# Two transformer blocks on one core: the order of the heads in the products that give the row maxima

### What is the reference?

```python
# first attention: the keys 51 to 255 are masked out (307 stay), Q and K are rotated
scores = jnp.einsum('bhqd,bhkd->bhqk', Q, K) / np.sqrt(hd)
probs = jax.nn.softmax(scores, axis=-1)
out = jnp.einsum('bhqk,bhkd->bhqd', probs, V)
# second attention
scores = jnp.einsum('bhqd,bhkd->bhqk', q, k) / jnp.sqrt(Hd)
weights = jax.nn.softmax(scores, axis=-1)
out = jnp.einsum('bhqk,bhkd->bhqd', weights, v)
```

### Which lines change?

The maxima products of a sequence take another order. Before, unit n is head n // 4 and query tile n % 4: four units of one head, then four of the next. Now eight units are the four tiles of two neighbouring heads in turns, the odd head first. In the first attention the number of units in a round is even: 4, 6, 6 in turns for 5, 5, 6. In the second it stays at four. TensorE and VectorE both take head and tile from the new function; the units read, write and compute what they did.

```diff
-            units = maxima(64 * b + lead + 64 * r // rounds, 64 * b + lead + 64 * (r + 1) // rounds)
+            units = maxima(64 * b + lead + 2 * (32 * r // rounds), 64 * b + lead + 2 * (32 * (r + 1) // rounds))
             before = [("pv", (b * rounds + r - 1) // rounds, (r - 1) % rounds)] if b or r else []
             plan += [("score", b, 4 * r)] + units[0:1] + side[0] + [("score", b, 4 * r + 1)] + units[1:2] + side[1]
             plan += [("score", b, 4 * r + 2)] + units[2:3] + before + [("score", b, 4 * r + 3)] + units[3:4] + side[2] + units[4:]
...
+def max_unit(n):
+
+    h = 2 * (n // 8) + 1 - n % 2
+    return h, n // 2 % NT
...
@@ VectorE
                     if kind == "max":
                         n = 64 * b + j
-                        h, qt, par = j // NT, j % NT, b % 2
+                        (h, qt), par = max_unit(j), b % 2
...
@@ TensorE
                     if kind == "max":
                         n = 64 * b + j
-                        h, qt = j // NT, j % NT
+                        h, qt = max_unit(j)
```

### Where does the old version spend its time?

How to read it: one execution, slowest core, us unless ns; L and a number is a source line. 1 busy time by engine, 2 the same in 40 slices (tenths; PEclk the granted TensorE clock), 3 DMA queues, 4 the chain that set the end, 5 groups by cost and what they waited for, 6 DMA issues and landing times.

```text
span 1396.4 us, 16190 instructions
## 1 busy us (share of the span) xinstructions
PE 1248.0 (89%) x5968; PEld 779.7 (56%) x5968; DVE 819.4 (59%) x1690; ACT 478.7 (34%) x866; POOL 179.3 (13%) x121
## 2 busy tenths in 40 slices
PE   5689988998958899999999999679899999889996
PEld 1243343444436677777777777533344443358885
DVE  3465575655766665564655646547576868644444
ACT  0024444545422222222222222112464646653221
POOL 5421131201021010110100100240001010110000
PEclk9668999978568999999999999866898999999999
DMA  6631323231013010110100000071434345000000
GB/s 216 89 62 41 68 41 58 57 46 38 1 37 115 1 38 1 38 37 1 37 1 1 0 1 0 1 138 41 89 52 92 62 89 121 21 1 1 16 16 31
DMA packets 36686, 62.69 MB, mean 45 GB/s; under 512 B 8160, under 2 KB 18432, under 8 KB 35200
## 3 DMA queue, kind: packets, MB, share of 16 engines
q1 hardware_dynamic: 36608, 61.67, 19.6%
HBM read 44.19 MB, written 17.46 MB: 44 GB/s over the span
## 4 chain that ended last, share of the span: by engine, by line
PE 71%; DVE 13%; DMA 5%; SPq 3%; POOL 3%; ACT 2%; issue 2%; DVEq 0%; POOLq 0%; ACTq 0%
PE bank L1247 22%; PE bank L1257 13%; PE bank L1194 8%; PE bank L1209 8%; PE bank L1134 6%; PE bank L1175 4%; DMA ks<-park 4%; DVE mx L937 3%; PE bank L1289 3%; SPq L467 2%; PE bank L1159 2%; PE bank L1238 2%; DMA park<-st_lo 1%; PE bank L1219 1%; DVE stats L727 1%
## 5 line engine op out<-in xcount | busy, mean ns | idle before, releaser
L937 DVE TENSOR_REDUCE mx<-bank 128x1 f32<-128x307 f32 (+1 forms) x512 | 271.7, 576 | 103.7 <-PE bank L1175 102.4
L636 ACT ACTIVATE probs<-bank 128x512 f32<-128x512 f32 (+1 forms) x448 | 247.9, 593 | 194.8 <-PE bank L1194 191.8
L1175 PE MATMUL bank<-ks,qs 48*128 48x308 f32 (+1 forms) x512 | 191.7, 455 | 40.3 <-DMA ks<-park 23.1
L1194 PE MATMUL bank<-qs,ks 64*128 64x512 f32 (+1 forms) x448 | 181.8, 513 | 18.6 <-ACT probs L636 18.6
L677 ACT ACTIVATE silu<-bank 128x512 f32<-128x512 f32 x96 | 57.4, 598 | 340.7 <-PE bank L1247 340.7
L1194 PEld LDWEIGHTS bank<-qs,ks 64*128 64x128 f32 (+1 forms) x448 | 69.5, 188 | 186.8 <-ACT probs L636 118.9
L1002 DVE TENSOR_TENSOR prod<-bank,silu 128x512 f32<-128x512 f32 x96 | 66.4, 692 | 175.7 <-PE bank L1289 175.5
L1247 PE MATMUL bank<-x_th,m_hi 128*128 128x512 f32 x384 | 153.4, 400 | 0.0
L1247 PE MATMUL bank<-x_th,m_lo 128*128 128x512 f32 x384 | 152.4, 397 | 0.0
L1247 PE MATMUL bank<-x_tl,m_hi 128*128 128x512 f32 x384 | 151.0, 393 | 0.0
L1175 PEld LDWEIGHTS bank<-ks,qs 48*128 48x128 f32 x512 | 98.7, 213 | 84.5 <-DVE mx L937 44.3
(11 more groups left out here) (171 smaller groups left out, 1741.1 us busy)
## 6 DMA issues: line engine op xcount, KB each, us to landing
qs<-park SPq DMA_DIRECT2D x96, 128.0 KB, 4.3
m_raw<-in_moe SPq DMA_DIRECT2D x8, 1152.0 KB, 5.2
park<-st_hi SPq DMA_DIRECT2D x24, 256.0 KB, 2.0
park<-st_lo SPq DMA_DIRECT2D x24, 256.0 KB, 2.3
ks<-park SPq DMA_DIRECT2D x48, 128.0 KB, 7.1
ks<-park SPq DMA_DIRECT2D x48, 76.8 KB, 6.1
f_raw<-in_ffn SPq DMA_DIRECT2D x1, 3072.0 KB, 10.4
x_t<-in_x_t SPq DMA_DIRECT2D x4, 512.0 KB, 8.0
```

Source lines behind the costliest of these rows:

```text
L636: nc.scalar.activation(probs[0:n, s % P_RING, :], score_b[s % SCORE_N][0:n, :], ACT.Exp, scale=HD ** -0.5).then_inc(L.exp_done, 1)
L937: V.reduce_max(mx[:, par, qt, h:h + 1], max_b[n % MAX_N][:, first:], AX).then_inc(L.max_done, 1)
L1175: mm(max_b[n % MAX_N][:, first:], qs[b % 2][rows, h // 2, qt * P:(qt + 1) * P], ks[b % 2][rows, h // 2, first:], start=True, stop=True).th ...
L1194: mm(score_b[s % SCORE_N][0:n, :], ks[b % 2][rows, h // 2, at:at + n], qs[b % 2][rows, h // 2, :], start=True, stop=True).then_inc(L.score ...
```

### How long did it take before?

| | |
|---|---|
| median of three runs | 1398.12 us |
| span of the profiled execution | 1396.4 us (its page gives no other time of its own) |
| TensorE busy (records of matmuls) | 1248.0 us, 89% |
| VectorE busy | 819.4 us, 59% |
| ScalarE busy | 478.7 us, 34% |
| VectorE maxima reductions, line 937 | 271.7 us, x512; 683 ns each with 512 columns |
| ScalarE exponentials, line 636 | 247.9 us, x448 |
| TensorE maxima products, line 1175 | 191.7 us, x512, 455 ns |
| TensorE score products, line 1194 | 181.8 us, x448, 513 ns |
| TensorE P.V products, line 1209 | 134.1 us, x896 |

### What was predicted before the run?

The prediction took TensorE's own stream to bound the kernel in both attentions. Gross savings of 27 and 12 us, less 13 and 3 us for lost overlaps and 9 us for waits, net 14 us: 1384 us expected, between 1368 and 1399.

### What happened to the run time?

The edit saved 1.1% of the run time.

The kernel after the change takes 1382.78 us, the median of four runs (1379.35 to 1389.0), against 1398.61 us before on the same chip. The ratio is 0.9891, with a 95% interval of 0.9851 to 0.993: 1.1% or 15.8 us faster.

A forecast was written before the change was run, and what follows sets the result against it.

The forecast's parts named there:

- TensorE's own stream is the path, and that overlap shortens it: Both attentions: TensorE, busy 87.10 of 90 us and 91.74 of 100 us, sets the pace; only shortening its stream saves time.
- a pair on one half costs 0.21 us more than a pair on two: Score and maxima product ahead of P.V: 0.55 us on the same half, 0.34 us on different halves.
- 27 us gross: Second attention: saving before deductions, 64 rounds x 2 slow pairs x 0.21 us, as no slow pair remains.
- lost overlaps: Scores no longer overlap the maxima product ahead, about once a round: 13 us off in second attention, 3 us in first.
- 9 us for waits in both attentions: Deduction: three scores 0.34 us apart wait for ScalarE's 596 ns exponentials with two score banks; maxima reductions are near too.
- even numbers of units cost next to nothing: First attention: 4, 6, 6 units a round in place of 5, 5, 6 were given next to no cost.
- the first attention's 9 us: First attention: estimated 12 us gross, 48 x 2 x 0.13, less 3 us for scores that no longer overlap, before waits.
- the granted clock might fall and make the kernel slower: Attentions: clock falls by 0.08 over some 380 us, 30 us come back, 1414 us; slower by over 1% had chance 0.10.
- The sum of 14 us: Whole kernel: net saving forecast from both attentions, 27 + 12 - 13 - 3 - 9 us.

### Why was the prediction right, and where its terms were off?

The change lets each maxima product stand behind a score product on the other half of the rows. It made the kernel 1.1% faster (1398.61 to 1382.78 us; forecast 1384, with 1368 to 1399 as range). The main cause: in the second attention one product less per round has to wait for its half of the rows, which saved 0.22 to 0.24 us in each of 28 of the 54 rounds that are at the full clock in both profiles. The total came out right; the terms behind it in part did not, and some of their errors cancelled.

**That TensorE's own stream is the path, and that overlap shortens it: right, and the main cause.** Between the profiled executions of before and after (15.5 us apart) the rounds of the second attention lose 10.1 us, and 54 of these 63 rounds, at the full clock in both, lose 6.1 us. With the order changed in the second attention alone they lose the same to 0.1 us, and the kernel took 1385.91 us (ratio 0.9937). With the two heads swapped, so that each maxima product stands behind a score on its own half and everything else of the change stays, the kernel was slower than before, 1400.87 us (ratio 1.0047). So the halves decide, and they do it in two ways. Between a P.V product and a projection, which use all rows, the number of products on the fuller half counts and not their order: rounds with a projection take 4.49 us in the old order (two and three products), 4.26 us after the change and with the heads swapped (two and two), and 4.72 us with three and three. In rounds without a side step ScalarE holds the last two scores back, and the halves of the last pair ahead of P.V decide: 3.10 us where they differ, 3.33 us where they don't.

**That a pair on one half costs 0.21 us more than a pair on two: right in size, but the pair is not what to count.** Ahead of a P.V product it was 0.67 us against 0.43 us. With three of four products on one half in every stretch of a round with a projection, the two stretches were 0.24 and 0.22 us longer than after the change. With the heads swapped all pairs stand on one half, and such stretches were no longer at all.

**That 27 us gross shrink by lost overlaps and by ScalarE to some third of it in the second attention: right in kind, too small in size, and one reason was missed.** 54 rounds with two slow pairs each would give 54 x 2 x 0.21 = 22.7 us, and 6.1 us came, so 16.6 us are missing in these rounds alone. The forecast took off 13 us for lost overlaps in the whole second attention and 9 us for waits in both attentions. The rounds show three parts. Twelve of the 54 hold at most one maxima product and changed by less than 0.1 us together, where 5.0 us were counted: the forecast took all 64 rounds to hold four. 28 rounds gave 6.4 us and not 11.8: the old order had one product too many on a half per round and not two, which is what the 13 us stood for. The other 14 lost 0.4 us in place of gaining 5.9: eight of them took 3.10 to 3.15 us already, the floor that the exponentials and two score banks set; one, just behind the wait for the stacks, became 0.47 us longer; what holds the rest was not measured.

**That even numbers of units cost next to nothing: wrong at the full clock, and the first attention's 9 us did not come.** In the first attention, 4, 6, 6 units for 5, 5, 6 with the old order cost 3.4 us over 30 full-clock rounds (160.95 to 164.35 us); that kernel took 1400.05 us (ratio 1.0033, with an interval of 0.9999 to 1.0067). Why they cost this was not looked into. The new order gains 3.7 us on the same rounds and ends at 160.68 us, so at the full clock the first attention gives 0.3 us where 9 us were forecast ahead of waits. Nearly all of the 3.6 us that its rounds show comes from rounds with time at the low clock, and with the first attention left as it was and only the second changed these rounds took 2.3 us less too (286.9 to 284.6 us). So the first attention is not shown to have gained.

**That the granted clock might fall and make the kernel slower: it went the other way.** Over the whole execution the time at the low clock is 258.1 us before and 230.0 us after, and in the second attention's rounds 35.8 and 19.7 us, most of it at and behind TensorE's wait for the next sequence's stacks. The nine rounds of the second attention that are not at the full clock in both traces give 4.0 us, though that wait grew from 7.9 to 13.0 us. This part is not firm: a second kernel with the old order there had 26.3 us at the low clock. With TensorE asking for the stacks a round later, the old and the new order had 17.6 and 7.8 us at the low clock and still differed by 11.0 us, 8.1 us of them in rounds at the full clock. How much the clock gave by itself is not shown. Whether a shorter stream makes it rise sooner stays open, though the order with three of four products on one half had the longest time at the low clock (53.4 us). The sum of 14 us came close to the measured 15.8 us partly by luck: this unforecast part made up for the first attention.

### What carries over to other kernels?

Products with half of the rows overlapped here only with products of the other half, and only between two steps that use all rows. Count, for each such stretch, the products on its fuller half, and take 0.23 us for each that comes on top at 512 columns and the full clock; their order within the stretch did not matter, unless a wait for another engine cut the stretch in two. Count only rounds that hold such products. Then ask which stretches are set by another engine: here two score banks and 0.59 us exponentials put a floor of 3.10 us under a round. Compare traces round by round among rounds at the full clock; that repeated to 0.1 or 0.2 us in sums of some 190 us, while whole executions of one kernel spread over 10 us.

### What did the runs show of the hardware?

TensorE started products on different halves in another order than the program's, and they ended in the program's. In the second attention of the kernel before, 38 of the 54 scores that follow a maxima product of the other half have a record that begins over 50 ns, mostly 0.33 us, ahead of that maxima product's. The ends can be read from the semaphore updates that the trace holds for every product: in the second attention they come in the program's order in all eight kernels. With the two heads swapped, a score and its maxima product on the odd half, then both on the even half, start at 0, 0.34, 0.01 and 0.35 us and report at 0.51, 0.75, 0.79 and 0.82 us (medians of 63 stretches at the full clock). The last reports 0.03 us behind the third, which is on its own half, while the second, which did run behind the first on one half, reports 0.24 us behind it. So the third had run beside the first, as its record says, and reported late. In the kernel before, a score that starts ahead of its turn reports 0.78 us behind its start (median at the full clock), others 0.41 to 0.51 us. By the Trainium skill, page "TensorE: Matmul & The Clock Gate", the list of what overlaps and what doesn't, matmuls keep program order in start and end; the ends agree here, the starts do not, and the measurement decides.

A side finding: asking for the next sequence's stacks a round later gave 1385.18 us with the old order, against 1395.23 us for the kernel before timed beside it (ratio 0.9914), nearly as much as the change under study. With the new order in the second attention on top it was 1371.11 us (ratio 0.9817).
